# Token shift of the residual by SBUF copies, scores and values cut into quarters, and a new order on every engine, in an eight-core transformer kernel

**Profiler page.** The page is one execution under the profiler, slowest core; times in us unless marked ns, Lnnn a source line. Parts: engine busy times, 40 slices in busy tenths (PEclk is TensorE's granted clock), DMA queues, the critical chain, the costliest instruction groups (busy, mean ns, idle before and its releaser), DMA issues.

```text
span 748.4 us, 26490 instructions; the slowest of 8 cores (736.8 to 748.4 us)
## 1 busy us (share of the span) xinstructions
PE 595.8 (80%) x10967; PEld 507.7 (68%) x10967; DVE 519.3 (69%) x1033; ACT 505.4 (68%) x1121; POOL 486.3 (65%) x307
## 2 busy tenths in 40 slices
PE   3126878887987986888987898898898789988875
PEld 1015557775776875676876776787787678777764
DVE  5986566776766775677676776767677777776644
ACT  2412486775878784788775786887787678878651
POOL 1673685875668685468676567877677776677601
PEclk9658799998999997999898998999999999999987
DMA  8010420524212242122243213252205032222200
GB/s 244 12 28 1 113 58 3 143 60 110 73 52 70 76 114 70 51 59 66 79 112 87 58 37 87 59 153 79 60 2 142 24 98 55 56 59 59 59 2 18
DMA packets 37414, 52.14 MB, mean 70 GB/s; under 512 B 6704, under 2 KB 18864, under 8 KB 37296
## 3 DMA queue, kind: packets, MB, share of 16 engines
q1 hardware_dynamic: 36048, 49.66, 24.8%
q10 hardware_dynamic: 1248, 0.79, 0.4%
HBM read 19.43 MB, written 0.33 MB: 26 GB/s over the span
## 4 chain that ended last, share of the span: by engine, by line
PE 70%; issue 13%; POOL 3%; ACT 2%; DVE 2%; DMA 0%; SPq 0%; POOLq 0%; DVEq 0%; ACTq 0%
PE bank L1062 17%; PE bank L1011 16%; PE bank L1106 7%; PE sim L1094 6%; PE bank L1045 6%; PE bank L1126 6%; PE bank L1142 5%; PE sim L1085 2%; PE bank L1149 1%; ACT prob L813 1%; PE bank L1114 1%; PE bank L1113 1%; PE bank L1116 1%; POOL rot_k L671 1%; POOL rot_k L726 1%
## 5 line engine op out<-in xcount | busy, mean ns | idle before, releaser
L716 POOL TENSOR_TENSOR rn<-ss,neghalf 128x16 f32<-128x16 f32 x60 | 173.9, 2915 | 6.4 <-DVE ss L856 6.4
L667 POOL TENSOR_TENSOR rot_k<-k_tok,tab 128x1024 f32<-128x1024 f32 x30 | 70.8, 2360 | 150.1 <-DVE k_tok L866 150.1
L813 ACT ACTIVATE prob<-sim,off,qsc 128x64 f32<-128x64 f32 x480 | 145.5, 443 | 0.4
L784 ACT ACTIVATE v_tok<-bank 128x512 f32<-128x512 f32 x60 | 35.9, 599 | 122.8 <-PE bank L1062 122.8
L1062 PE MATMUL bank<-w_hi,xs_hi 128*128 128x512 f32 x180 | 94.1, 523 | 7.5 <-ACT sq L768 2.9
L1045 PE MATMUL bank<-v_win,pT 64*32 64x64 f32 x3840 | 50.9, 228 | 49.3 <-issue 48.4
L854 DVE TENSOR_REDUCE ss<-sq 128x16 f32<-128x1024 f32 x60 | 72.8, 1214 | 24.7 <-ACT sq L776 24.7
L1094 PE MATMUL sim<-kT,qT 64*32 64x64 f32 x3840 | 56.8, 234 | 29.8 <-issue 29.8
L1045 PEld LDWEIGHTS bank<-v_win,pT 64*32 64x32 f32 x3840 | 42.8, 107 | 54.8 <-issue 53.1
L1062 PE MATMUL bank<-w_lo,xs_hi 128*128 128x512 f32 x180 | 77.0, 428 | 1.5 <-issue 1.5
L1062 PE MATMUL bank<-w_hi,xs_lo 128*128 128x512 f32 x180 | 76.6, 426 | 0.0
(11 more groups left out here) (156 smaller groups left out, 1493.8 us busy)
## 6 DMA issues: line engine op xcount, KB each, us to landing
v_win<-v_tok SPq DMA_DIRECT2D x180, 128.0 KB, 2.4
w_whole<-wqkv SPq DMA_DIRECT2D x18, 512.0 KB, 5.0
v_win<-v_tok SPq DMA_DIRECT2D x108, 64.0 KB, 2.0
wo_sb<-wo SPq DMA_DIRECT2D x6, 512.0 KB, 4.7
w_sb<-w SPq DMA_DIRECT2D x6, 384.0 KB, 5.0
w_sb<-w2b SPq DMA_DIRECT2D x6, 192.0 KB, 4.7
qk_sb<-qk_rows SPq DMA_DIRECT2D x6, 128.0 KB, 6.4
rot_sb<-rot SPq DMA_DIRECT2D x1, 640.0 KB, 9.6
```

Source lines behind the costliest of these rows:

```text
L667: eng.tensor_tensor(heads(dst[:, 0, :]), heads(src), tab[:, b, n, t, :].unsqueeze(1).to_broadcast([P, m, DH]), ALU.mult)
L716: nc.gpsimd.tensor_tensor(rn[:, w, :], ss[:, w, :], neghalf[:], ALU.pow).then_inc(rn_ready[w], 1)
L813: i = nc.scalar.activation(prob[:, h, :], sim[:, h % 2, (h // 2) * KEYS:(h // 2 + 1) * KEYS], ACT.Exp, bias=off[:, h:h + 1], scale=qsc[:, ...
```

**Timings so far.**

| | before |
|---|---|
| median of 3 runs | 748.34 us (747.66 to 754.22) |
| the profiled execution | 750.23 us, span of its slowest core 748.4 us |
| spans of the eight cores | 736.8 to 748.4 us |
| mean granted TensorE clock of the cores | 0.909 to 0.924 |
| busy, share of the span | TensorE 80%, VectorE 69%, ScalarE 68%, GpSimd 65% |
| chain that ended last | TensorE 70%, "issue" 13%, GpSimd 3%, all others 2% or less |

**Reference program.**

```python
def shift_tokens(t):
    a, s = jnp.split(t, 2, -1)
    s = jnp.pad(s, ((0, 0), (1, 0), (0, 0)))[:, :-1]
    return jnp.concatenate([a, s], -1)
...
        qkv = x @ Wqkv                      # (n, 128) @ (128, 3 * 1024)
        q = l2norm(q) * qs
        k = l2norm(k) * ksc
        q = q * cos * scale + rotate_half(q) * sin * scale
        k = k * cos * inv + rotate_half(k) * sin * inv
        # 16 heads of 64; windows of 32 queries look at 64 keys (their own window and the one before)
        sim = jnp.einsum('bhwie,bhwje->bhwij', bq, bk2) * QK_SCALE
        attn = jax.nn.softmax(jnp.where(mask, -jnp.finfo(sim.dtype).max, sim), -1)
        out = jnp.einsum('bhwij,bhwje->bhwie', attn, bv2)
        return out.reshape(b, n, INNER) @ Wo
...
        xn = (x - mu) / jnp.sqrt(var + 1e-05) * g + bln
        a, gate = jnp.split(xn @ W1 + b1, 2, -1)
        return a * jax.nn.gelu(gate, approximate=False) @ W2 + b2
...
    for i in range(6):
        x = attn_layer(shift_tokens(x), Wqkv[i], q_scale[i], k_scale[i], Wo[i]) + x
        x = ffn_layer(shift_tokens(x), ln_g[i], ln_b[i], W1[i], b1[i], W2[i], b2[i]) + x
```

**Change tried.** The residual is laid out in three half rows of 64 channels: the half that gets shifted, the half that doesn't, and a third that holds the shifted copy of the first. The host permutes the channels of the weights to fit. After each residual sum SyncE issues a copy within SBUF of 127 rows and one of the halo row, and TensorE's five matmuls for the attention's input become one transpose; those for the feed-forward's input are gone, since its statistics read the copy in SBUF. Scores and values are issued in quarters, those of the scores one by one among other matmuls, three of the values in a row. The bias of the linear half is added in the same VectorE instruction that multiplies by the gate. All engines have new orders (those of VectorE, ScalarE and GpSimd are not shown): the scores of a tile now come one step later than its projections, the values two, the output three, the feed-forward four and its sum five, one step more each than before for most, so there is one step more in all. The next layer's small weights are loaded earlier.

```diff
-        x_tok = sb("x_tok", [P, NT, C])
+        x_tok = sb("x_tok", [P, NT, 3, C // 2])
+        x_rows = x_tok[:, :, 0:2, :].rearrange("p t a c -> p t (a c)")
         x_in = sb("x_in", [P, NT, C])
-        turn_sb = sb("turn_sb", [P, 3, P])
-        ident, shift, to_first = turn_sb[:, 0, :], turn_sb[:, 1, :], turn_sb[:, 2, :]
+        turn_sb = sb("turn_sb", [P, P])
+        ident = turn_sb[:]
...
-        x1 = sb("x1", [P, 3, C])
+        x1 = sb("x1", [P, NT, 3, C // 2])
+        x1_rows = x1[:, :, 0:2, :].rearrange("p t a c -> p t (a c)")
...
+                def shift_rows(rows, t, count):
+                    b = t % NT
+                    sp.dma_start(rows[1:, b, 2, :], rows[:P - 1, b, 0, :]).then_inc(count, 16)
+                    if b:
+                        sp.dma_start(rows[0:1, b, 2, :], rows[P - 1:, b - 1, 0, :]).then_inc(count, 16)
...
+                    if tile(s - 3):
+                        wait_tile(sp, x_added, s - 3)
+                        shift_rows(x1, s - 3, x1_shifted)
+                    if tile(s - 4) and s - 4 < LAST:
+                        wait_tile(sp, f_added, s - 4)
+                        shift_rows(x_tok, s - 4, x_shifted[(s - 4) % 2])
...
-                    nc.vector.tensor_tensor(x1[:, f % 3, :], x_tok[:, f % NT, :], wo_ps, ALU.add).then_inc(x_added, 1)
+                    nc.vector.tensor_tensor(x1_rows[:, f % NT, :], x_rows[:, f % NT, :], wo_ps, ALU.add).then_inc(x_added, 1)
+
+                def shifted_x1(f):
+                    return x1[:, f % NT, 1:3, :].rearrange("p a c -> p (a c)")
 
                 def statistics(f):
-                    wait_tile(dve, f_shifted, f)
-                    layer_norm_stats(dve, [fx_ps], fst, fmv, f_stats, f_aggr, f + 1)
+                    dve.wait_ge(x1_shifted, shifts(f))
+                    layer_norm_stats(dve, [shifted_x1(f)], fst, fmv, f_stats, f_aggr, f + 1)
...
-                def add_bias(f):
-                    wait_tile(dve, f_lin, f)
-                    wait_tile(dve, f_h, f - 1)
-                    p = lpar[:, layer(f) % 2]
-                    nc.vector.tensor_tensor(flin[:], lin_ps, p[:, B1A:B1A + 3].unsqueeze(2).to_broadcast([P, 3, P]),
-                                            ALU.add).then_inc(f_lin_read, 1)
+                    nc.vector.tensor_scalar(fxn[:], shifted_x1(f),
+                                            fmv[:, 0, 0:1], frs[:, 0:1], ALU.subtract, ALU.mult).then_inc(f_norm, 1)
 
                 def gate_values(e):
                     wait_tile(dve, f_gelu, e)
-                    wait_tile(dve, f_lin_read, e)
-                    nc.vector.tensor_tensor(fh[:, 0:2, :], flin[:, 0:2, :], fh[:, 0:2, :], ALU.mult)
-                    nc.vector.tensor_tensor(fh[0:FC[2], 2, :], flin[0:FC[2], 2, :], fh[0:FC[2], 2, :], ALU.mult).then_inc(f_h, 1)
+                    wait_tile(dve, f_lin, e)
+                    p = lpar[:, layer(e) % 2]
+                    for c in range(3):
+                        i = nc.vector.scalar_tensor_tensor(fh[0:FC[c], c, :], lin_ps[0:FC[c], c, :], p[0:FC[c], B1A + c:B1A + c + 1],
+                                                           fh[0:FC[c], c, :], ALU.add, ALU.mult)
+                    i.then_inc(f_h, 1)
...
-                def values(a):
-                    pe.wait_ge(v_placed[a % 2], v_moves(a))
-                    for h in range(2):
-                        wait_tile(pe, tp_read[h], a)
-                        wait_last(pe, (tk_read[h], a + 1))
-                    for i in range(PAIRS):
+                def values(a, part):
+                    if part == 0:
+                        pe.wait_ge(v_placed[a % 2], v_moves(a))
+                        wait_last(pe, (to_read[0], a - 1), (tk_read[0], a + 1))
+                        wait_last(pe, (tk_read[1], a + 1))
+                    wait_tile(pe, tp_read[part // 2], a)
+                    for i in range(2 * part, 2 * part + 2):
                         for w in range(NW):
                             for e in range(2):
...
-                    last.then_inc(av_done, 1)
+                    if part == 3:
...
                 def turn_values(a, h):
                     for e in range(2):
                         wait_tile(pe, o_ready[e], a)
+                    if h == 0:
+                        wait_last(pe, (tk_read[0], a + 2), (tp_read[0], a + 1))
                     turn(h, [[o_tok[:, i]] for i in pairs_of(h)], to_done[h])
...
-                    wait_tile(pe, tq_read[part], s)
-                    wait_tile(pe, tk_read[part], s)
-                    for i in pairs_of(part):
+                    wait_tile(pe, tq_read[part // 2], s)
+                    wait_tile(pe, tk_read[part // 2], s)
+                    for i in range(2 * part, 2 * part + 2):
                         for w in range(NW):
                             for h in range(2):
...
-                    if part == 1:
+                    if part == 3:
...
-                def shift_attention(f):
-                    wait_tile(pe, x_added, f)
-                    halo = f % NT > 0
-                    nc.tensor.matmul(fx_ps[:, 0:C // 2], ident, x1[:, f % 3, 0:C // 2], start=True, stop=True)
-                    i = nc.tensor.matmul(fx_ps[:, C // 2:], shift, x1[:, f % 3, C // 2:], start=True, stop=not halo)
-                    if halo:
-                        i = nc.tensor.matmul(fx_ps[:, C // 2:], to_first, x1[:, (f - 1) % 3, C // 2:], start=False, stop=True)
-                    i.then_inc(f_shifted, 1)
...
                 def turn_input(n):
-                    wait_tile(pe, f_added, n - NT)
+                    if n < NT:
+                        pe.wait_ge(x_shifted[int(n in GROUPS[1])], 32)
+                    else:
+                        for e in (n - NT - 1, n - NT):
+                            if e // NT == (n - NT) // NT:
+                                pe.wait_ge(x_shifted[e % 2], shifts_of_parity(e))
                     wait_tile(pe, xs_split, n - 1)
-                    halo = n % NT > 0
-                    nc.tensor.matmul(xs_ps[0:C // 2, :], x_tok[:, n % NT, 0:C // 2], ident, start=True, stop=True)
-                    i = nc.tensor.matmul(xs_ps[C // 2:, :], x_tok[:, n % NT, C // 2:], shift, start=True, stop=not halo)
-                    if halo:
-                        i = nc.tensor.matmul(xs_ps[C // 2:, :], x_tok[:, n % NT - 1, C // 2:], to_first, start=False, stop=True)
-                    i.then_inc(x_turned, 1)
+                    nc.tensor.transpose(xs_ps, x_tok[:, n % NT, 1:3, :].rearrange("p a c -> p (a c)"), ident).then_inc(x_turned, 1)
 
                 for s in STEPS:
+                    if tile(s - 1):
+                        turn_k(s - 1, 0)
+                    if tile(s):
+                        project_k(s, 0)
+                        project_k(s, 1)
+                    if tile(s - 1):
+                        scores(s - 1, 0)
+                    if tile(s - 4):
+                        turn_normed(s - 4)
+                    if tile(s - 1):
+                        turn_k(s - 1, 1)
+                        scores(s - 1, 1)
+                    if tile(s):
+                        project_q(s, 0)
+                    if tile(s - 3):
+                        turn_values(s - 3, 0)
+                    if tile(s - 1):
+                        scores(s - 1, 2)
+                    if tile(s - 4):
+                        gate(s - 4)
+                    if tile(s - 1):
+                        scores(s - 1, 3)
+                    if tile(s - 4):
+                        linear(s - 4)
+                    if tile(s):
+                        project_q(s, 1)
                     if tile(s - 2):
-                        turn_values(s - 2, 0)
+                        values(s - 2, 0)
+                    if tile(s - 3):
+                        attention_out(s - 3)
+                    if tile(s - 2):
+                        values(s - 2, 1)
+                        values(s - 2, 2)
+                        values(s - 2, 3)
+                    if tile(s):
+                        project_v(s, 0)
+                    if tile(s - 4):
+                        second_half(s - 4)
+                    if tile(s):
+                        project_v(s, 1)
+                    if tile(s - 2):
+                        turn_values(s - 2, 1)
+                    if tile(s):
+                        turn_q(s, 0)
+                        turn_q(s, 1)
+                    if tile(s - 1):
+                        turn_probs(s - 1, 0)
                     if tile(s + 1):
                         turn_input(s + 1)
-                    if tile(s - 3):
-                        gate(s - 3)
-                        linear(s - 3)
-                    if tile(s):
-                        turn_q(s, 1)
-                        turn_q(s, 0)
-                    if tile(s - 2):
-                        attention_out(s - 2)
-                    if tile(s + 1):
-                        project_k(s + 1, 1)
```

(146 more changed lines are left out.)

68 lines of the change are left out of this document (21 added, 47 removed).

**Effect.** The kernel now needs 9.5% less time.

The kernel after takes 679.55 us (median of 4 runs, 679.11 to 680.47); before, run beside it, took 750.58 us (747.66 to 754.22). The ratio is 0.905, 95% interval 0.901 to 0.908: 71 us less. The profiled execution took 679.56 us, the span of its slowest core is 677.8 us.

What follows compares the result with a forecast made beforehand. The prediction took TensorE to set the end, its issue gaps being the largest reachable part. Sum: 748 - 55 (gaps) - 27 (shift matmuls) + 15 (copies) + 6 (one more step) = 687 us, range 656 to 725 us for 8 in 10.

Steps and rivals of the forecast that it cites:

- term of the gaps: TensorE's issue waits before score and value matmuls: spreading these matmuls among other work takes back 55 of 78 us.
- term of the shift's matmuls: TensorE's shift matmuls for the feed-forward's and attention's inputs: dropping them saves 0.9 us per tile, 27 us over 30.
- The costs: Added time: DMA copies between layers and in the statistics, 15 us; one more step of fill and drain, about 6 us.
- The path to the other side: Instruction supply limited by mean rate, gaps only move, late copies delay inputs: about 757 us; slower by over 1%: 0.07.

**Why the prediction was right.**

**The main cause.** Before, TensorE stood still for 78.2 us in front of score and value matmuls, with no engine to wait for; after, for 2.8 us. These were gaps in the supply of its instructions, made by 256 short matmuls and their weight loads in a row. Put back into one row in the kernel after, with the same matmuls and everything else of the change kept, they brought such gaps back to 63 us and took the time from 679.6 to 776.4 us; with half of these matmuls left out the gaps in front of the values fell from 57.8 to 10.0 us at the same place. In 101 gaps of 1 us or more, over six kernels, TensorE went on 2.2 to 3.5 us after a 16 KB packet of the instruction queue had started, and the gaps of that one-row kernel stand a multiple of 256 instructions apart.

What decides is how fast 256 instructions pass. Counted in steps of 256 from such a gap, between 100 and 650 us, the kernel before has 27 stretches that passed in under 2 us, and TensorE stood still for 0.8 to 5.6 us behind each; behind its 37 stretches of 6 us or more it stood for 0.02 us on average. The kernel after has no stretch under 2 us. The Trainium skill, "Runtime: NRT & Kernel Launch", section "Instruction fetch mechanics", states that an engine refills its instructions in blocks of 16 KiB, 256 instructions, and calls the price of crossing a boundary mostly hidden. The traces agree on the block (86 packets of 16 KB on that queue, and the spacing of the gaps). On the price they agree only where the instructions pass slowly: a one-row tile runs over two boundaries in its row, and TensorE stood still for 0.2 us at the first and 2.2 us at the second in the tile where they fell at 358 and 362 us.

**The forecast's term of the gaps, 55 of the 78 us taken back, was right in mechanism and too small: it was 75 us.** It left 23 us of issue time to the three value quarters that still stand in a row, and these 96 matmuls pass in 1.1 us with no gap. It also left out the clock: behind about half of the gaps the granted clock is 0.50 for 2 to 4 us (0.66 and 0.50 in the two stretches behind one of them), and the attention's output took 3.38 us instead of 2.05. Of the 97 us that the single row costs, 60 us are more issue time and 13 us a wait for the gate; the other 24 us are mostly this slow clock, as TensorE's busy time for the same matmuls rose by 25 us (575.8 to 600.9), though in tiles at a clock of 1.00 it did not (17.6 to 17.9 us and 17.7 to 17.9 us). From before to after the clock's mean in the layers went from 0.94 to 0.99:

```profile
250.00:550.00 300.00, 257.82 (x5048) 223.48 (x5047) 209.37 (x427) 225.85 (x507) 207.04 (x119) 0.94 0.29 76
250.00:550.00 300.00, 290.52 (x5757) 233.75 (x5757) 239.45 (x503) 267.45 (x599) 244.27 (x140) 0.99 0.36 90
```

The Trainium skill, "TensorE: Matmul & The Clock Gate", Part 1, describes these two levels, 1.2 and 2.4 GHz, with the lower one granted after idleness; the rows agree on the levels and that the lower one follows idle time, in 15 of 25 gaps of the one-row kernel.

**The term of the shift's matmuls, 27 us, was right as their price.** Adding the same number of matmuls to the kernel after cost 28.4 us (708.0 against 679.6 us), which also shows that TensorE is the limit there through the layers, though ScalarE is busy for 87 to 91 of 100 us. That a tile's work hardly fell without them is told below.

**The costs, 15 us for the copies and 6 us for one more step, came to about 19 us together, and what can be placed is most likely all the copies'.** TensorE stands for half a microsecond in front of the input's transpose in 20 tiles, 10.6 us, and the copy is named for another 0.6 us; most likely the 10.6 us are the copy too, since the sum that it starts from ends at 422.57 us and the transpose follows at 426.29, but the trace does not name it. At the start the first input is transposed at 80.5 us instead of 72.9, 7.6 us later, and SyncE is issuing the first copies from 70.2 to 79.8 us. The one more step can't be seen by itself: from the last input's transpose to the end it is 69.2 us, against 73.1 before.

**What the sum did not have: the same TensorE work takes longer in the new order.** Before, a tile at full clock took 20.05 us from one input to the next (360.85 to 380.90):

```profile
360.85 0.32 PE L1149 MATMUL bank<-turn_sb,x_tok 128*64 128x128 f32 x1
...
375.16 0.76 PE L1045 MATMUL bank<-v_win,pT 64*32 64x64 f32 x52 [1.24 <-issue]
...
379.24 0.39 PE L1062 MATMUL bank<-w_hi,xs_hi 128*128 128x512 f32 x1 [0.99 <-issue]
...
380.90 0.32 PE L1149 MATMUL bank<-turn_sb,x_tok 128*64 128x128 f32 x1
```

It stood still for 2.23 us of that, so 17.8 us of work, 0.95 of it for the shift; 16.9 us should remain. After, it is 18.25 less 0.5 us of waiting: 17.75 us. The other tiles at a clock of 1.00 say the same: 17.6 to 17.9 us of work before, 17.7 us in nearly all after. The 0.9 us per tile, some 26 us, ate most of what the gap term was short of; so the time of 679.6 us came within 8 us of the forecast 687 partly because two misses cancel, which is luck. Why the work takes longer stays open. The spreading of the short matmuls is not the whole reason, as the single row in the kernel after leaves it at 17.6 to 17.9 us, also without the shift.

**The path to the other side, a supply limited by its mean rate with gaps that only move, did not happen:** the same 16 KB packets came (86 against 88), in 71 us less. A supply limited by its rate could not have done that.

**Why the spreading alone was not enough.** Cutting and spreading alone, in the kernel before, took 37 us of issue time away and gave only some 6 us (741.9 us, ratio 0.993), as waits for ScalarE and VectorE grew by at least 18.5 us and the tiles' own TensorE work by some 0.8 us each. With the deeper pipeline and the new orders, but with the shift's work back on TensorE, the kernel takes 708.0 us, 0.948 of before. That is the share of order and depth together, with the copies' cost and the merged bias in it; how it splits between the single engines' orders was not tried.

**What to carry to other kernels.**

Look for idle time of an engine that no one released, inside long rows of very short instructions; if the work left behind it shifts by a constant from one iteration to the next, it is a boundary in the instruction stream, and in these traces a packet of the instruction queue starts 2.2 to 3.5 us ahead of where the row goes on. Count the instructions from one such gap to the next, weight loads and semaphore instructions included; here the count is a multiple of 256, and where 256 of them passed in under 2 us the engine stood still. Cut such rows and put long instructions between them, but first see that this other work is ready at that point; if it isn't, make the pipeline deeper, or the gap turns into a wait with a name. Count the slow clock that can follow a gap of an otherwise busy TensorE as part of its price. And measure a tile's work, without its gaps, in the old order and in the new: it need not be the same.

**What the runs showed of the hardware that was not expected.**

- A gap of 2.06 us cost at least 1.3 us more in the work behind it: 16 records in 3.38 us at a clock of 0.50 to 0.66, against 2.05 us at 1.00. One of 2.24 us, in the same kernel, was followed by a clock of 1.00.
- A row of 256 short matmuls (512 instructions) had a gap in every tile from the third on, two rows of 128 with some 1.6 us of other work between them still 36.5 us of gaps in all, a row of 96 nearly none (2.0 us).
- Where the idle time stands is set by a count of instructions, in steps of 256, and not by the work: the same row was interrupted 41, 21 and 1 matmuls before its end in three tiles.
- The same 16 matmuls can take longer to get through in another neighbourhood at the same clock of 1.00: attention's output 1.71 us from its start to the next matmul's before (384.46 to 386.17) and 1.98 us after (417.53 to 419.51), the turns of q 1.75 us (382.71 to 384.46) and 1.94 us (423.22 to 425.16). Why stays open.
